# Products on zeros ahead of the first work, values by three passes, and the last two down chunks token by token

### What does this kernel compute?

```python
x = x + recurrent_block(layernorm(x))      # a = tanh(n Wa), b = n Wb, scan h = a h + b, C, O, norm, feed-forward, P
# cross attention: 16 heads of 16
q, k, v = n @ Wq.T + bq, context @ Wk.T + bk, context @ Wv.T + bv
x = x + softmax(mask(q k^T / 4)) v
# mixture: all 8 experts, 1024 wide, on every token
h = silu(n @ w_gate[e]) * (n @ w_up[e])
x = x + sum_e cw[:, e] * (h @ w_down[e])
```

### What was edited?

Three things. (1) VectorE clears half a tile, and TensorE multiplies six times on these zeros before it waits for the constants. (2) Wv is split into a high and a low part, the split context of a batch lies in one of two buffers instead of one, and values of batches 2 to 7 go in three passes. (3) For the last expert's last two chunks the down products take the hidden activations as weights and the down matrix as the moving operand, so that the result has tokens on the partitions; the sum up to there is weighted, added and transposed before them, and the last two chunks are weighted by cw and added to x per batch, with five output transfers instead of four.

```diff
+OUT_PARTS = (slice(0, 2), slice(2, 4), slice(4, 6), slice(6, 7), slice(7, 8))
...
+IDLE = 6
...
+            pe.wait_ge(idle_ready, 1)
+            for n in range(IDLE):
+                mm(bank[:, 7, 0:HALF], hT[:, 0, 0:P], hT[:, 0, half(0)], start=True, stop=True)
...
+            dve.memset(hT[:, 0, half(0)], 0.0).then_inc(idle_ready, 1)
...
+                if b >= 2:
+                    ts = slice(t * KT, (t + 1) * KT)
+                    pe.wait_ge(wv_ready, 2)
+                    three_passes([bank[0:KT, vbank, 0:D]],
+                                 [[(cxhi[b % 2][:, n, ts], cxlo[b % 2][:, n, ts], wvhi[:, n, :], wvlo[:, n, :])
+                                   for n in range(KB)]]).then_inc(v_done, 1)
+                    return
...
-                if b > 2:
-                    pool.wait_ge(k_done, KB * b)
-                pool.tensor_copy(cxhi[:, :, 0:SK], cxt[b % 2][:, :, :]).then_inc(ctx_high, 1)
+                if b > 3:
+                    pool.wait_ge(k_done, KB * (b - 1))
+                    pool.wait_ge(v_done, NK * (b - 1))
+                pool.tensor_copy(cxhi[b % 2][:, :, 0:SK], cxt[b % 2][:, :, :]).then_inc(ctx_high, 1)
                 pool.wait_ge(ctx_high, b - 1)
-                pool.tensor_tensor(cxlo[:, :, 0:SK], cxt[b % 2][:, :, :], cxhi[:, :, 0:SK].bitcast(F32),
+                pool.tensor_tensor(cxlo[b % 2][:, :, 0:SK], cxt[b % 2][:, :, :], cxhi[b % 2][:, :, 0:SK].bitcast(F32),
                                    ALU.subtract).then_inc(ctx_ready, 1)
...
+            act.activation(wvhi, wsq[:, W_V, :, :], ACT.Copy).then_inc(wv_ready, 1)
...
+            pool.wait_ge(wv_ready, 1)
+            pool.tensor_tensor(wvlo, wsq[:, W_V, :, :], wvhi.bitcast(F32), ALU.subtract).then_inc(wv_ready, 1)
...
-            at(pool, acc_done, KB * (E - 1))
-            for h in range(2):
-                pool.wait_ge(last_out, 2 * h + 1)
-                pool.tensor_tensor(acc[:, 0, half(h)], acc[:, 0, half(h)], yw[:, 0, half(h)], ALU.add)\
-                    .then_inc(last_added0, 1)
+            at(pool, y_out, KB * (E - 1) + 1)
+            pool.tensor_tensor(acc[:, 0, :], acc[:, 0, :], yw[:, 0, :], ALU.add).then_inc(acc_done, 1)
...
-                dve.wait_ge(last_done, h + 1)
-                for m in range(KB):
-                    at(dve, acc_done, KB * (E - 2) + m + 1)
-                    dve.tensor_tensor(yw[:, m, half(h)], bank[:, 4 + 2 * m + h, 0:HALF],
-                                      cwb[:, E - 1, half(h)], ALU.mult).then_inc(last_out, 1)
-                dve.wait_ge(last_out, 2 * h + 2)
-                dve.tensor_tensor(acc[:, 1, half(h)], acc[:, 1, half(h)], yw[:, 1, half(h)], ALU.add)\
...
+            def last_pair():
+
+                e, n = E - 1, NPAIR - 1
+                hidden_block(0, e, n)
+                hidden_block(1, e, n)
+                hidden_low(e, n, 0)
+                weigh(e, 0)
+                weigh(e, 1, NF - 2)
+                at(dve, y_out, KB * E)
+                at(dve, acc_done, KB * e + 1)
+                dve.tensor_tensor(acc[:, 1, :], acc[:, 1, :], yw[:, 1, :], ALU.add).then_inc(acc_done, 1)
+                hidden_block(2, e, n)
+                hidden_block(3, e, n)
+
+            def add_sum(n):
+
+                dve.wait_ge(acc_turned, n + 1)
+                dve.tensor_tensor(xs[:, 2 * n:2 * n + 2, :], bank[0:S, 4 + n, :].rearrange("s (b d) -> s b d", b=2),
+                                  xs[:, 2 * n:2 * n + 2, :], ALU.add).then_inc(acc_read, 1)
+
+            last_pair()
+            add_sum(0)
+            add_sum(1)
+            hidden_low(E - 1, NPAIR - 1, 1)
+            add_sum(2)
+            add_sum(3)
+            for b in range(B):
+                if b % 2 == 0:
+                    dve.wait_ge(token_done, b // 2 + 1)
+                    dve.wait_ge(acc_read, b // 2 + 1)
+                dve.scalar_tensor_tensor(xs[:, b, :], bank[0:S, b // 2, (b % 2) * D:(b % 2 + 1) * D],
+                                         cw[:, b, E - 1:E], xs[:, b, :], ALU.mult, ALU.add).then_inc(fin_out, 1)
...
+            def last_pair():
+
+                e, n = E - 1, NPAIR - 1
+                up_block(0, e, n)
+                up_block(1, e, n)
+                for k in range(4):
+                    down_part(e, n - 1, *divmod(k, 2), last=NF - 3)
+                up_block(2, e, n)
+                up_block(3, e, n)
+
+            def turn_sum(n):
+
+                for m in range(KB):
+                    for b in range(2):
+                        ins = pe.transpose(bank[0:S, 4 + n, b * D + m * P:b * D + (m + 1) * P],
+                                           acc[:, m, seq(2 * n + b)], ident)
+                ins.then_inc(acc_turned, 1)
+
+            def token_down(c, n):
+
+                wh, wl = chunk(whi, (NF - 2 + c) % RING, 2), chunk(wlo, (NF - 2 + c) % RING, 2)
+                for b in (2 * n, 2 * n + 1):
+                    for i, (a, w) in enumerate(((hhi, wh), (hhi, wl), (hlo, wh))):
+                        ins = mm(bank[0:S, n, (b % 2) * D:(b % 2 + 1) * D], a[:, c, seq(b)], w,
+                                 start=(b % 2, c, i) == (0, 0, 0), stop=(b % 2, c, i) == (1, 1, 2))
+                if c:
+                    ins.then_inc(token_done, 1)
+
+            last_pair()
+            at(pe, acc_done, KB * E)
+            for n in range(4):
+                turn_sum(n)
             pe.wait_ge(d_lo, NPAIR * (E - 1))
-            for m in range(KB):
-                down_part(E - 1, NPAIR - 1, 0, m)
-            last_down()
-
+            pe.wait_ge(gate_out, 2 * NPAIR * (E - 1))
+            pe.wait_ge(sum_out, NM * NPAIR * (E - 1))
+            at(pe, h_split, 8 * E - 1)
+            at(pe, block_out, 4 * NPAIR * (E - 1))
             for n in range(4):
-                for m in range(KB):
-                    pe.wait_ge((last_added0, last_added1)[m], n // 2 + 1)
-                    for b in range(2):
-                        ins = pe.transpose(bank[0:S, n, b * D + m * P:b * D + (m + 1) * P],
-                                           acc[:, m, seq(2 * n + b)], ident)
-                ins.then_inc(fin_done, 1)
+                token_down(0, n)
+            at(pe, h_split, 8 * E)
+            for n in range(4):
+                token_down(1, n)
 
 
 # ---- launch: one core; the host only lays data out ----
```

More of the change, by code:

```diff
@@ L129, in decoder_layer @@
         wkhi, wklo = (w[:, 0:KB * D].rearrange("p (k f) -> p k f", k=KB) for w in (whi, wlo))
-        cxhi, cxlo = (w[:, DOWN:DOWN + KB * (SK + 1)].rearrange("p (k t) -> p k t", k=KB) for w in (whi, wlo))
+        wvhi, wvlo = (w[:, KB * D:2 * KB * D].rearrange("p (k f) -> p k f", k=KB) for w in (whi, wlo))
+        cxhi, cxlo = ([w[:, o:o + KB * (SK + 1)].rearrange("p (k t) -> p k t", k=KB) for o in (DOWN, 2 * KB * D)]
+                      for w in (whi, wlo))
         ghi, glo = (ghi0, ghi1), (glo0, glo1)
@@ L240, in decoder_layer @@
         turned, turned_out = sem("turned"), sem("turned_out")
+        idle_ready = sem("idle_ready")
         ab_done, a_ready, b_ready, h_ready = sem("ab_done"), sem("a_ready"), sem("b_ready"), sem("h_ready")
@@ L259, in decoder_layer @@
             sem, ("st_done", "exp_done", "pv_done", "oT_out", "o_turned", "o_step", "o_read", "o_out"))
-        att_consts, wk_ready, ctx_high, ctx_ready = map(sem, ("att_consts", "wk_ready", "ctx_high", "ctx_ready"))
+        att_consts, wk_ready, wv_ready, ctx_high, ctx_ready = map(sem, ("att_consts", "wk_ready", "wv_ready", "ctx_high", "ctx_ready"))
         q_shift, p_added, passed = sem("q_shift"), sem("p_added"), sem("passed")
@@ L266, in decoder_layer @@
             sem, ("w_hi", "w_lo", "g_done", "u_done", "silu_ready", "h_float", "hhi_ready", "h_split"))
-        chunk_used, y_out, acc_done, fin_done, fin_out = map(
-            sem, ("chunk_used", "y_out", "acc_done", "fin_done", "fin_out"))
+        chunk_used, y_out, acc_done, fin_out = map(sem, ("chunk_used", "y_out", "acc_done", "fin_out"))
         xt_float, xt_high, xt_ready = sem("xt_float"), sem("xt_high"), sem("xt_ready")
@@ L273, in decoder_layer @@
         block_done, block_out, y_done = sem("block_done"), sem("block_out"), sem("y_done")
-        last_done, last_out, last_added0, last_added1 = map(
-            sem, ("last_done", "last_out", "last_added0", "last_added1"))
+        token_done, acc_turned, acc_read = sem("token_done"), sem("acc_turned"), sem("acc_read")
         START = ((chunk_used, RING), (silu_ready, 1), (h_float, 2), (h_split, 1), (y_out, 1), (acc_done, 3), (block_out, 2))
@@ L479, in _ @@
             ov = out.rearrange("b s d -> s b d")
[L480 to L483, removed]
+            for bs in OUT_PARTS:
+                sp.wait_ge(fin_out, bs.stop)
+                sp.dma_start(ov[:, bs, :], xs[:, bs, :]).then_inc(out_done, 16)
+            sp.wait_ge(out_done, 16 * len(OUT_PARTS))
         @block.gpsimd
@@ L586, in _ @@
             pool.wait_ge(f2_done, 2 * NF)
```

(55 more changed lines are left out.)

### Where does the old version spend its time?

One profiled execution on the slowest core, in us unless ns is written; L12 is line 12 of the kernel. 1 busy time (PEld: TensorE's weight loads), 2 busy tenths in 40 slices (PEclk: granted clock), 3 DMA queues, 4 the chain that ended last, 5 costly groups with the idle time before them and its releaser, 6 DMA issues.

```text
span 720.2 us, 12181 instructions
## 1 busy us (share of the span) xinstructions
PE 693.1 (96%) x4092; PEld 605.7 (84%) x4092; DVE 449.2 (62%) x885; ACT 310.1 (43%) x505; POOL 374.8 (52%) x412
## 2 busy tenths in 40 slices
PE   4999998999999899999999999999999999999996
PEld 2679876878888688989999999999999999999995
DVE  4673456555665856657666656657666756656755
ACT  1445334643554634434543453444344444544530
POOL 5634325555553635845565655745834835755521
PEclk9999999999999999999999999999999999999999
DMA  8255026736653005402022021120220220210001
GB/s 308 73 178 144 14 91 171 183 115 190 182 132 103 1 5 214 165 0 88 1 88 77 10 87 31 56 87 0 87 87 0 87 87 0 87 59 30 1 0 52
DMA packets 41717, 60.81 MB, mean 84 GB/s; under 512 B 9832, under 2 KB 31208, under 8 KB 41296
## 3 DMA queue, kind: packets, MB, share of 16 engines
q1 hardware_dynamic: 41680, 60.33, 27.2%
HBM read 51.37 MB, written 8.94 MB: 84 GB/s over the span
## 4 chain that ended last, share of the span: by engine, by line
PE 77%; DVE 2%; issue 1%; ACT 1%; DVEq 0%; ACTq 0%
PE bank L1579 26%; PE bank L1948 19%; PE bank L1923 17%; PE bank L1705 3%; PE bank L1747 3%; PE bank L1721 2%; PE bank L1888 2%; PE bank L1731 2%; PE bank L1661 2%; ACT prob L819 1%; PE bank L1623 0%; PE bank L1756 0%; PE bank L1859 0%; PE bank L1712 0%; DVE yw L1511 0%
## 5 line engine op out<-in xcount | busy, mean ns | idle before, releaser
L674 POOL TENSOR_TENSOR wlo<-raw,whi 128x512 fp32r<-128x512 f32 x28 | 37.9, 1353 | 148.0 <-ACT whi L969 148.0
L991 ACT ACTIVATE hhi<-hidw 128x896 fp32r<-128x896 f32 x56 | 53.1, 949 | 117.1 <-PE bank L1948 117.1
L1579 PE MATMUL bank<-qhl,whi 128*128 128x448 f32 x352 | 100.8, 367 | 0.5 <-DVE qhl L1312 0.5
L1452 DVE TENSOR_TENSOR hidw<-bank,sg 128x448 f32<-128x448 f32 x112 | 69.6, 622 | 40.4 <-PE bank L1579 40.2
L1460 DVE TENSOR_TENSOR hlo<-hidw,hhi 128x896 fp32r<-128x896 f32 x56 | 66.6, 1189 | 43.1 <-ACT hhi L991 43.1
L1443 DVE TENSOR_TENSOR sg<-bank,kept 128x448 f32<-128x448 f32 x112 | 69.2, 618 | 34.6 <-PE bank L1923 34.4
L1222 DVE CUSTOM_DVE_ANT_0 scored<-bank,mbias 112x375 f32<-112x375 f32 x128 | 65.1, 546 | 32.4 <-PE bank L1705 30.4
L1948 PE MATMUL bank<-hhi,wlo 128*128 128x448 f32 x228 | 83.7, 367 | 0.0
L1948 PE MATMUL bank<-hlo,whi 128*128 128x448 f32 x228 | 83.4, 366 | 0.0
L1948 PE MATMUL bank<-hhi,whi 128*128 128x448 f32 x228 | 83.4, 366 | 0.0
L1579 PEld LDWEIGHTS bank<-qhl,whi 128*128 128x128 f32 x352 | 65.5, 188 | 6.9 <-DVE qhl L1312 0.7
(11 more groups left out here) (228 smaller groups left out, 1616.6 us busy)
## 6 DMA issues: line engine op xcount, KB each, us to landing
keys<-k_dram SPq DMA_DIRECT2D x48, 188.0 KB, 3.4
raw<-gate SPq DMA_DIRECT2D x16, 512.0 KB, 4.5
raw<-up SPq DMA_DIRECT2D x16, 512.0 KB, 5.4
raw<-down SPq DMA_DIRECT2D x16, 512.0 KB, 6.1
k_dram<-khl SPq DMA_DIRECT2D x16, 376.0 KB, 3.1
cwb<-cw_dram SPq DMA_DIRECT2D x1, 3584.0 KB, 11.2
qm<-q_dram SPq DMA_DIRECT2D x48, 56.0 KB, 2.7
wsq<-square SPq DMA_DIRECT2D x4, 512.0 KB, 10.6
```

Source lines behind the costliest of these rows:

```text
L674: pool.tensor_tensor(down_pair(wlo, n), down_raw(n), down_pair(whi, n).bitcast(F32), ALU.subtract).then_inc(d_lo, 1)
L991: act.activation(hhi[:, c, :].rearrange("p (h t) -> p h t", h=2), hidw[:, 2 * c:2 * c + 2, :], ACT.Copy)\
L1452: dve.tensor_tensor(hidw[:, k, :], bank[:, 2 + k % 2, 0:HALF], sgs[n % 2][:, (C11, C12, C21, C22)[k], :], ALU.mult).then_inc(block_out, 1)
L1579: last = mm(o, w, m, start=i == 0, stop=i == n - 1)
```

### What were the times without the change?

| what | value |
|---|---|
| median of three runs | 721.18 us |
| profiled execution, its own time | 722.14 us |
| its span in the profile | 720.2 us |
| TensorE matmul busy | 693.1 us (96%), 4092 records |
| VectorE, ScalarE, GpSimd busy | 62%, 43%, 52% |
| TensorE's idle time ahead of its first instruction | 9.4 us |
| chain of waits: share of TensorE | 77% |
| a weight load of 128 columns, as recorded | 188 ns |
| high part of a chunk (ScalarE), low part (VectorE) | 0.95 us, 1.19 us |

### What happened to the run time?

The kernel needs nearly the same time, 0.45% less.

| | before | changed |
|---|---|---|
| median (20 runs each) | 721.49 us | 718.95 us |
| ratio, 95% interval | | 0.9955 [0.9943, 0.9967] |
| lowest run | 719.94 us | 714.92 us |
| profiled execution, its own time | 722.14 us | 714.92 us |
| its span | 720.2 us | 713.1 us |

Two disturbed executions, of 850.58 and 1733.44 us, are left out of the ratio; the other 18 of the changed kernel spread from 714.92 to 721.62 us, those of the kernel before from 719.94 to 723.58. The profiled execution happens to be the fastest, so its trace shows what the change can bring, not what it brings as a rule.

The account below looks back on a forecast made before the run. TensorE, busy 96% of the span, was taken as the bound. Head 3.1, values 2.7 and tail 0.7 sum to 6.5 us off 721.2; less 0.6 us for later waits, the forecast was 715.3 us, range 712.8 to 718.0.

Parts of the forecast that it names:

- All three mechanisms: Idle products at the head, values in three single passes, and the new tail order: 3.1, 2.7 and 0.7 us.
- the head: Start of TensorE's stream: idle products during the fetch of x make the first real products start fast; gain 3.1 us.
- the tail: After the last up blocks: new order with 48 narrow products ends after 16.1 us, not 16.8; gain 0.7 us.
- the values: Value products: six single passes take 0.72 us instead of 0.87; eighteen save 2.7 us (1.6 to 4).
- 0.6 us for what later waits swallow: Deduction from the summed gain of 6.5 us, for gains lost in later waits.
- An early clock that doesn't hold: Head: TensorE's early fast pace is lost again; with narrow products bound by weight loads, 728 us.
- the strongest way to slower: Narrow products bound by weight loads at 0.188 us add 4.7 us to values, 3.3 us to tail.
- Slower: Whole kernel: the change makes it slower; chance 0.02, against 0.94 for faster by over 0.3%.

### Why was the prediction wrong, and where it was right?

The forecast was 715.3 us, 712.8 to 718.0; the median is 718.95, against 721.49 before. All three mechanisms were there and the sums for the head and the tail held in the fastest execution; the values brought less than forecast, and for the loss of most of the head's gain in other executions the forecast had only 0.6 us.

- **The main cause of the miss.** The forecast took 3.1 us for products on zeros that bring TensorE to its fast pace early, as a constant, and 0.6 us for what later waits swallow. The fastest execution shows the 3.1 us in full. In others the gain meets a second thing that had been free: VectorE's normalization of the second half of x. It took 1.4 us, or 4.7 us when GpSimd's work on the row vectors (bias sum and head weights) fell on it; one of its four instructions then took 3.33 us instead of 0.41. Before, TensorE came for that result at 17.6 us, within 0.2 us of the 17.8 at which even the long form ended; now it comes at 14.6. In the two traces with the long form the first feed-forward product, which the head brings forward from 45.45 to 42.37 us at best, started at 45.80 and, with more idle products, at 47.44 us: nothing of the head's gain was left. That this costs the median is shown by one added wait, GpSimd not before the normalization: 716.04 us, ratio 0.9908 [0.9893, 0.9923], where the change without it has 0.9955 [0.9943, 0.9967] and, run again, 0.9947 [0.9928, 0.9966]. The same wait in the kernel before changed nothing (0.9996 [0.9986, 1.0007]). So the wait gives back 2.8 to 3.4 us by the ratios and 2.0 to 3.5 by the medians. The size is the less certain part: the kernel with the wait had six runs, and the change without it was not run alongside on the same chip, so that both are compared through the kernel before; and how often the long form occurs is not known (two of the six traces with idle products and without the wait). The failed step is the head's 3.1 us taken as a constant, with "0.6 us for what later waits swallow" as its only correction: the 0.6 was read from nothing, and the runs lost 2 to 3.5. With the idle products left out the change kept a ratio of 0.9963, so with the two ratios above they brought it 0.6 to 1.2 us where 3.1 were forecast. The end of the normalization at 14.3 us, 3.3 us ahead of its use, was in the trace before, and so was one instruction of it stretched to 0.81 us.
- The Trainium skill's page "SBUF — State Buffer", section "Who interferes with whom", says that a VectorE instruction in a two-port mode, which `tensor_scalar` can enter, and a GpSimd one exclude each other for a whole instruction. The traces agree in that VectorE's instruction ended just behind GpSimd's (17.51 and 17.36 us), whatever its own 0.41 us; but it stood through three GpSimd instructions in a row, 3.17 us, not one. That it ran in such a mode is not shown here.
- **An early clock that doesn't hold** was named only in passing, within the strongest way to slower. It occurs: in four of the six traces with six idle products the granted clock fell from 2.4 to 1.2 GHz for 3.41 us behind them, the first real products took 4.8 to 4.9 instead of 3.25 us, and about 1.7 of the 3.1 us were lost. The forecast reckoned when the idle records would end at the latest and not how long TensorE would be idle behind them. They are a fixed number: when the fast pace comes earlier, they end earlier (after 6.2 us instead of 7.5), and TensorE is idle for 1.2 to 1.9 us before the real work, where it was 0.2 us in the fastest execution; with 1.0 us in one trace the clock held. With the wait on GpSimd in place, more idle products moved the median from 716.04 to 715.37 us with equal ratios (0.9908 and 0.9907), so the effect on the median is argued from the traces and not shown by the runs. The Trainium skill's page "TensorE: Matmul & The Clock Gate", section "HAM oscillation — how this bites in real kernels", describes a clock that falls back over a wait, so that the next products run slow; the traces agree in this, with up to 4.94 us for products that take 3.25 at the higher clock.
- **Values**, forecast 2.7 us for eighteen products in three passes: the pace was right (0.12 us a step, so about 2.7 us less TensorE work), the yield was 1.8 us by the spans of the fastest traces with float32 values and with three passes (714.9 against 713.1), both without a fall of the clock ahead of the last products. Part of the rest is a wait: TensorE's idle time for VectorE's row maxima rose from 2.4 to 3.0 us.
- **Tail**, forecast 0.7 us for the last two chunks token by token: 16.1 us from the last two up blocks to the end of the span, 16.8 before, as computed. The change with the old tail has a ratio of 0.9952, so the runs don't resolve it.
- **Slower**, by narrow products that each last as long as their weight load as recorded (188 ns), had a chance of 0.02, and didn't come: the weight loads of the value products, recorded at 186 ns, and those of the new tail, at 175, overlap the products and let a 256-column product start every 0.12 us. (The 728 us given for this case are 728.5 by the forecast's own terms.)

With the wait added, the kernel runs at 716.0 us and, with more idle products, at 715.4, close to the forecast. That is not a confirmation of its sum, since the values brought 0.9 us less than forecast; part of the agreement is luck, with the stretches at the lower clock, 1.3 us and more each, falling differently from execution to execution in either kernel.

### What carries over to other kernels?

Before counting a gain at the head as a gain at the end, list for each later operand when it was ready and when it was fetched: slack smaller than the gain, or slack that another engine's timing can eat, comes off it. Idle products that bring TensorE to its fast pace leave a gap before the real work whose length varies, as six of them ended after 6.2 to 7.5 us here; with the gap bridged the clock held at the start of the real work in both traces, but what that is worth in the median is not shown here. When the profiled execution is the fastest of twenty, read more than one trace of a kernel before dividing the time; here a second trace of the same kernel showed what the first did not.

### What did the runs show of the hardware?

A VectorE instruction of 0.41 us that met a row of three GpSimd instructions waited for all of them, 3.33 us, although each was an instruction of its own with 0.72 to 1.27 us; two traces have this. The one before it, which met a GpSimd instruction followed by a gap of 0.08 us, came through in 0.82 us.

The fall of TensorE's clock varies between executions of one program. In seven of the eleven traces, with and without the change, there is a stretch of 3.41 us in the attention block, starting at 108 to 111, 162 to 164 or 247 us (one trace has two). Those at 162 to 164 us follow 4 us in which TensorE was idle for 1.2; traces without the stretch have the same idle time there. By the distance between two landmarks in the traces they cost 1.3 to 1.6 us, less than the 1.7 us that such a stretch costs at the head. The two at 108 and 111 us cost nothing that can be read, and the execution with the one at 108 us still took 715.27 us, within 0.5 us of the best.

The granted clock in a view can read 1.00 while products still run at the slow pace: in the kernel before it does so from 12 to 18 us, where the first eight records take 5.54 us instead of 3.25.
